# The down adapter's first product in four 32-column tiles, its partial sums added by the second product's contraction

## What was changed

The four column groups of 32 no longer hold high, low, high, high of the same m. Each quarter q of the output's rows takes another m (m = 4 half + q), with a matmul of 32 columns for each of high x high, low x high and high x low. `za_ps` then holds four partial sums over m, one per quarter. The second product contracts over all 128 rows, and so adds the four partial sums; for this `zds` and `bd_blk` hold a full high and a full low part each, and the second product is three matmuls instead of one. There are 24 matmuls of 32 columns in place of 16 of 128. `add_blk` is picked with one copy per slot instead of two.

```diff
--- before.py
+++ after.py
@@ -145,11 +145,11 @@
 
         x0 = sb("x0", [P, GRP, T])
         agu_blk = sb("agu_blk", [P, KT, 4, SLOTS, RANK], f16)
-        add_blk = sb("add_blk", [P, MF, 4, SLOTS, RANK], f16)
+        add_blk = sb("add_blk", [P, MF, 2, SLOTS, RANK], f16)
         bgu_got = sb("bgu_got", [P, 2, FF])
         bd_got = sb("bd_got", [P, T])
         bgu_blk = sb("bgu_blk", [P, 2, MF, P], f16)
-        bd_blk = sb("bd_blk", [P, T], f16)
+        bd_blk = sb("bd_blk", [P, 2, T], f16)
         got0 = sb("got0", [P, GRP, C])
         w1_tab = sb("w1_tab", [P, NAD, C])
         mat0, mat1 = sb("mat0", [P, GRP, C]), sb("mat1", [P, GRP, C])
@@ -169,7 +169,7 @@
         hf = sb("hf", [P, 2, BLK])
         hs = sb("hs", [P, 2, MF, BLK], f16)
         zdf = sb("zdf", [P, BLK])
-        zds = sb("zds", [P, BLK], f16)
+        zds = sb("zds", [P, 2, BLK], f16)
         x3f = sb("x3f", [P, KT, BLK])
         x3s = sb("x3s", [P, 2, KT, BLK], f16)
         z3f = sb("z3f", [P, BLK])
@@ -531,12 +531,16 @@
                     mix1(j + 1)
                 if first:
                     pe.wait_ge(s_lo_pool, 1)
-                pe.wait_ge(s_dblk, 4 * (j + 1))
-                for m in range(MF):
-                    pe.wait_ge(hlo_done, 8 * j + m + 1)
-                    for h in range(2):
-                        last = nc.tensor.matmul(za_ps[:], add_blk[:, m].rearrange("p q s r -> p (q s r)"),
-                                                hs[:, h, m], start=m + h == 0, stop=m + h == MF)
+                pe.wait_ge(s_dblk, 2 * (j + 1))
+                for half in range(2):
+                    for a, h in ((0, 0), (1, 0), (0, 1)):
+                        for q in range(4):
+                            m = 4 * half + q
+                            if a == 0 and h == 0:
+                                pe.wait_ge(hlo_done, 8 * j + m + 1)
+                            last = nc.tensor.matmul(za_ps[q * Q:(q + 1) * Q, :],
+                                                    add_blk[:, m, a].rearrange("p s r -> p (s r)"), hs[:, h, m],
+                                                    start=half + a + h == 0, stop=half + h == 2)
                 last.then_inc(pe_zd, 1)
                 if last_block:
                     pe.wait_ge(y_done, 2 * j)
@@ -550,8 +554,8 @@
                     if c == 0:
                         pe.wait_ge(zdlo_done, j + 1)
                         pe.wait_ge(s_bdlo, j + 1)
-                    nc.tensor.matmul(pair_ps[c][:], bd_blk[:, cut], zds[:], start=False, stop=True
-                                     ).then_inc(pe_d, 1)
+                    three(pair_ps[c][:], bd_blk[:, 0, cut], bd_blk[:, 1, cut], zds[:, 0], zds[:, 1],
+                          False, True).then_inc(pe_d, 1)
 
 
             pe.wait_ge(s_zero, 1)
@@ -674,7 +678,7 @@
                     if m == 4 and not first:
                         y_copy(j - 1)
                     if m == 5:
-                        half(bd_blk[:], bd_got[:], WS).then_inc(s_bdhi, 1)
+                        half(bd_blk[:, 0], bd_got[:], WS).then_inc(s_bdhi, 1)
                     if m == 2 and not last_block:
                         x0_hi(j + 1)
                     if m == 5 and not last_block:
@@ -683,7 +687,7 @@
                 if not last_block:
                     x2_hi(j + 1)
                 act.wait_ge(zdf_done, j + 1)
-                half(zds[:], zdf[:]).then_inc(zdhi_done, 1)
+                half(zds[:, 0], zdf[:]).then_inc(zdhi_done, 1)
                 if not last_block:
                     b_hi(j + 1)
                 for c in range(KT):
@@ -836,9 +840,7 @@
                                               src.rearrange("p n k u h r -> p (n k u h) r")).then_inc(done, 1)
                     else:
                         src = src.rearrange("p n m h r -> p (n m) h r")
-                        nc.vector.tensor_copy(blk[:, :, 0:2, s, :], src).then_inc(done, 1)
-                        nc.vector.tensor_copy(blk[:, :, 2:4, s, :], src[:, :, 0:1, :].to_broadcast([P, MF, 2, RANK])
-                                              ).then_inc(done, 1)
+                        nc.vector.tensor_copy(blk[:, :, :, s, :], src).then_inc(done, 1)
 
             def h_lo(j, m):
                 dve.wait_ge(hhi_done, 8 * j + m + 1)
@@ -884,7 +886,7 @@
                         pick(ad0, add, add_blk, s_dblk)
                     if m == 6:
                         dve.wait_ge(s_bdhi, j + 1)
-                        lo(bd_blk[3 * Q:], bd_got[3 * Q:], bd_blk[3 * Q:], WS).then_inc(s_bdlo, 1)
+                        lo(bd_blk[:, 1], bd_got[:], bd_blk[:, 0], WS).then_inc(s_bdlo, 1)
                     if m == 6 and not last_block:
                         biases(dve, j + 1, ad)
                     if m == 3 and first:
@@ -914,7 +916,7 @@
                 nc.vector.tensor_tensor(tokens(zdf[:]), tokens(za_ps[:]), by_batch(mask2, j), ALU.mult
                                         ).then_inc(zdf_done, 1)
                 dve.wait_ge(zdhi_done, j + 1)
-                lo(zds[2 * Q:3 * Q], zdf[2 * Q:3 * Q], zds[2 * Q:3 * Q]).then_inc(zdlo_done, 1)
+                lo(zds[:, 1], zdf[:], zds[:, 0]).then_inc(zdlo_done, 1)
                 if not last_block:
                     pick(ad, agu, agu_blk, s_ablk)
                     pick(ad, add, add_blk, s_dblk)
```

## The program it belongs to

```python
def _lora_linear(x, W, A, B, adapter_indices):
    base = jnp.einsum('bsd,df->bsf', x, W)
    Ai = A[adapter_indices]            # down: [1024, 16] per batch
    Bi = B[adapter_indices]            # down: [16, 256] per batch
    lora = jnp.einsum('bsr,brf->bsf', jnp.einsum('bsd,bdr->bsr', x, Ai), Bi)
    return base + lora
...
x = x + _L0_cond_ref(x, itok_B_1_198, L0_cond_weights)
x = x + _L1_cond_ref(x, itok_B_0_7, L1_cond_weights, fside_8xS_0)
gate = _lora_linear(x, Wg, Ag, Bg, itok_B_0_7)
up = _lora_linear(x, Wu, Au, Bu, itok_B_0_7)
x = x + _lora_linear(silu(gate) * up, Wd, Ad, Bd, itok_B_0_7)
x = x + _L3_cond_ref(x, ...)           # again a matrix with adapters
```

## The kernel as it stood

| what | value |
|---|---|
| median time of 3 runs | 453.31 us |
| span of the profiled execution | 451.5 us |
| TensorE busy (matmuls) | 398.9 us, 88% |
| TensorE weight loads | 201.3 us, 45% |
| VectorE busy | 318.8 us, 71% |
| ScalarE busy | 195.1 us, 43% |
| GpSimd busy | 160.7 us, 36% |
| chain that ended last, by engine | PE 67%, DVE 18%, issue 5%, ACTq 4% |
| adapter's first product (line 538) | 128 matmuls, 379 ns each, busy 29.1 us |
| weight loads of the down product that waited for VectorE's x2f | 7 times, 4.5 us in all |
| in the last block, start of that product and of the down product | 424.46 and 427.91 us |

### One profiled run, no edit

How to read it: one execution, slowest core, us unless ns; L and a number is a source line. 1 busy time by engine, 2 the same in 40 slices (tenths; PEclk the granted TensorE clock), 3 DMA queues, 4 the chain that set the end, 5 groups by cost and what they waited for, 6 DMA issues and landing times.

```text
span 451.5 us, 6306 instructions
## 1 busy us (share of the span) xinstructions
PE 398.9 (88%) x2122; PEld 201.3 (45%) x2122; DVE 318.8 (71%) x651; ACT 195.1 (43%) x295; POOL 160.7 (36%) x175
## 2 busy tenths in 40 slices
PE   0048559899999999999999999999999999999993
PEld 0014234434554446544654465445554465446442
DVE  6787989986769666975688577767697569753521
ACT  0193416353443464345445345544434644453311
POOL 3375921374005630365016700661056303400402
PEclk9986959899999999999999999999999999999998
DMA  7840100031003110221004100411031102200101
GB/s 192 242 143 18 35 1 1 1 110 47 1 2 116 39 48 0 62 90 52 0 0 151 41 12 0 139 28 36 0 116 39 48 0 56 95 1 0 48 0 46
DMA packets 17299, 23.22 MB, mean 51 GB/s; under 512 B 10056, under 2 KB 12360, under 8 KB 17160
## 3 DMA queue, kind: packets, MB, share of 16 engines
q0 software_dynamic: 6688, 18.10, 12.9%
q1 hardware_dynamic: 1816, 3.54, 2.2%
q10 hardware_dynamic: 8784, 1.44, 1.9%
HBM read 18.88 MB, written 4.19 MB: 51 GB/s over the span
## 4 chain that ended last, share of the span: by engine, by line
PE 67%; DVE 18%; issue 5%; ACTq 4%; ACT 2%; DVEq 1%; POOL 1%
PE bank L394 19%; PE bank L396 19%; PE bank L395 19%; PE bank L538 3%; PE bank L492 3%; DVE diag L736 2%; ACTq L593 2%; DVE hf L862 2%; PE bank L494 2%; DVE hs L722 2%; DVE bgu_blk L723 2%; PE bank L477 1%; DVE diag L722 1%; DVE x2f L782 1%; DVE wgu L723 1%
## 5 line engine op out<-in xcount | busy, mean ns | idle before, releaser
L394 PE MATMUL bank<-x2s,wgu 128*128 128x512 f16 x256 | 97.4, 380 | 2.3 <-DVE hf L862 2.0
L396 PE MATMUL bank<-x2s,wgu 128*128 128x512 f16 x256 | 97.3, 380 | 0.0
L395 PE MATMUL bank<-x2s,wgu 128*128 128x512 f16 x256 | 97.3, 380 | 0.0
L663 ACT ACTIVATE silu<-bank 128x512 f32<-128x512 f32 x64 | 38.1, 595 | 114.5 <-PE bank L492 114.4
L862 DVE SCALAR_TENSOR_TENSOR hf<-bank,silu 128x512 f32<-128x512 f32 x64 | 44.1, 690 | 42.2 <-ACT silu L663 31.9
L366 POOL COPY rows_b_blk<-rows_b 128x1 uint32 (+1 forms) x7 | 3.9, 551 | 148.9 <-issue 148.9
L338 POOL DMA_INDIRECT out_x<-y,rows_out x31 | 31.3, 1009 | 57.4 <-ACT y L585 43.9
L394 PE MATMUL bank<-hs,wdd 128*128 128x512 f16 x128 | 48.6, 380 | 1.1 <-DVE x2f L782 0.9
L395 PE MATMUL bank<-hs,wdd 128*128 128x512 f16 x128 | 48.5, 379 | 0.0
L396 PE MATMUL bank<-hs,wdd 128*128 128x512 f16 x128 | 48.5, 379 | 0.0
L585 ACT ACTIVATE hs<-hf 128x512 f16<-128x512 f32 x64 | 39.9, 624 | 15.0 <-DVE hf L862 14.4
(11 more groups left out here) (200 smaller groups left out, 718.6 us busy)
## 6 DMA issues: line engine op xcount, KB each, us to landing
wgu_raw<-in_L_cond_Wg SPq DMA_DIRECT2D x2, 512.0 KB, 7.0
wgu_raw<-in_L_cond_Wu SPq DMA_DIRECT2D x2, 512.0 KB, 10.9
wd_raw<-in_L_cond_Wd SPq DMA_DIRECT2D x1, 1024.0 KB, 12.7
ad_raw<-in_L_cond_Ad ACTq DMA_DIRECT2D x1, 512.0 KB, 17.5
out_x<-y,rows_out POOLq DMA_INDIRECT x31, 2.4
got<-in_L_cond_weights,rows_blk POOLq DMA_INDIRECT x28, 2.4
x<-in_x,rows_blk POOLq DMA_INDIRECT x28, 2.8
y<-in_L_cond_W ACTq DMA_DIRECT2D x1, 256.0 KB, 5.4
```

The source lines that it names most:

```text
L394: nc.tensor.matmul(ps, whi, vhi, start=start, stop=False)
L395: nc.tensor.matmul(ps, wlo, vhi, start=False, stop=False)
L396: return nc.tensor.matmul(ps, whi, vlo, start=False, stop=stop)
L663: nc.scalar.activation(silu[:, m % 2], gate_ps[m % 2][:], ACT.Silu, scale=INV).then_inc(silu_done, 1)
```

## On the chip

The kernel needs nearly the same time, 0.46% more.

After the change the kernel takes 454.79 us (median of 8 runs, 453.57 to 456.16) against 452.70 us before in the runs that go with it: a ratio of 1.0046, 95% interval 1.0024 to 1.0068. That is +2.1 us, between +1.1 and +3.1.

What follows compares the result with a forecast made beforehand. VectorE was taken to bound the kernel where the change acts, with TensorE busy 88%. Seven boundaries at 0.28 us (2.0) plus 0.86 - 0.2 in the last block gave +2.6 us, 455.9 us, range 453.5 to 461.

Steps and rivals of the forecast that it cites:

- The tiles run side by side, but their gain falls into a wait: First product, each block: 1.3 us instead of 3.45, but the 2.1 us gained falls into the down product's x2f wait.
- Even without that wait most of the 2.1 us is out of reach: First product's second half: needs the last hs low part, ready at 189.5, so it ends near 190.2.
- The cost of the second product: Second product, each block: 0.86 us more; 0.58 absorbed at the boundary, 0.28 left, and 0.86 in the last block.
- The missed term: Block boundary: VectorE's chain there was to hardly move; no gain from it was in the sum.
- The removed copies bring nothing: VectorE: the removed add_blk copies lie in front of a wait for ScalarE and bring nothing.
- The tiles were to give 0.2 us there: Last block, no x2f wait: the down product was to start at 427.6 to 427.8 instead of 427.91, 0.2 us sooner.
- TensorE's clock did not fall: In front of the first product's second half: new idle time of 1.6 us might cost TensorE's clock; no chance given.

## Afterwards

### Why the prediction was right, and where its terms were off

The forecast was 455.9 us from 453.3, +2.6 us, slower; measured was +2.1 us (1.1 to 3.1).

**Main cause.** The kernel is slower because the adapter's second product went from one matmul to three, and the shorter first product gives nothing back. With the second product cut to one matmul the changed kernel takes 0.9954 of the time before instead of 1.0046, 4.2 us less, and the old kernel with three matmuls there takes 1.0111, 5.0 us more. With the first product put back to sixteen full-width matmuls the changed kernel takes 1.0044, the same as with tiles.

**The tiles run side by side, but their gain falls into a wait: right.** The forecast said that the tiles save 2.1 us of TensorE's time in each block, and that the down product behind them cannot start sooner. Eight of the tiles' matmuls start in two steps of 0.216 us, so four run at once. Yet the down product writes the banks that VectorE is still copying into x2f, and counted from the start of the mixing step (24 small matmuls in front of the product), it starts after 4.76 us with tiles and after 4.80 without. The two limits nearly coincide: without tiles TensorE's sixteen matmuls end last, 0.04 us after x2f would have let the down product go, and the profile shows no wait of TensorE anywhere in the loop; with tiles it is x2f that ends last. With the first half of the down product in an idle bank the wait is gone, it starts after 4.31 us, and only then do tiles pay: 0.9973 with them, 1.0031 without. The Trainium skill, "TensorEngine Tiling (Array Packing)", section "Tiling Modes", puts a drain at each change of tiling mode. The trace agrees, and the drain is small: the last mixing matmul starts at 185.53 and the first tile at 185.68, 0.15 us apart, where the untiled product comes 0.05 us behind it.

**Even without that wait most of the 2.1 us is out of reach: right.** hs, the input of the product, comes in eight parts, and VectorE writes the low float16 part of each. The second half of the tiles needs the last of these, which is ready at 186.27 + 1.47 = 187.74, 2.06 us after the product's start; the nine matmuls left then take 0.82 us. Of the sixteen full-width matmuls only the last two need that part, and eleven have started before it is ready. So without tiles the down product starts 190.88 - 189.58 = 1.30 us after that part, and with tiles and an idle bank 188.38 - 187.57 = 0.81 us after it: 0.49 of the 2.1 us can be won.

**The cost of the second product: the right mechanism, its size too low.** The forecast put it at 7 x 0.28 + 0.86 = 2.8 us. It lengthens the stretch from the down product to the next block by 0.87 us (0.86 forecast). At the block's boundary 0.58 of it was to vanish into the time in which TensorE stood idle for VectorE's zu. That was read off one block, where the gap is 0.59; over blocks 1 to 6 it is 0.53 on average, and with the three matmuls in the old kernel the period rises by 0.34 us. In the first stretch, from the first gate adapter matmul to block 1, nothing is absorbed (+0.88 us). By its trace the second product alone costs 3.6 us, by the two timed comparisons 4.2 and 5.0.

**The missed term.** The forecast said that VectorE's chain would hardly move. It moved by 0.24 us a block, through one instruction, the low part of bd_blk. On partitions 96 to 127 it waited for the end of the instruction before it (232.51 + 0.68 = 233.19, start 233.23) and held up the next one until its own end (233.65, start 233.68). On all 128 partitions it starts at 231.64 before the end of its forerunner at 231.72. The Trainium skill, "VectorE: DVE Perf Modes", section "Two Vector instructions with no wait between them", says that an instruction whose start quadrant differs from the last one's is held until the earlier ones are finished; these rows agree. They do not separate the start from the number of partitions, since both changed together. VectorE's queue runs without a pause from this instruction to x2f, and the gather of the next block's adapter rows waits for it too (it begins 0.23 us after the instruction's end in both traces), so the 0.24 us shorten both ways to the block's boundary. The cleanest measure is between kernels with three matmuls in the second product, in which TensorE no longer waits at the boundary: the old kernel with the narrow low part has a period of 48.49 us, the changed one 48.25, and the changed one without tiles 48.27. The old kernel with that single instruction widened took 0.998 of its time (0.9953 to 1.0006), an interval that still holds no change, with a period 0.39 us shorter in its trace. The 0.15 us beyond 0.24 may be the spread of the old kernel, whose periods differ by 0.6 us within one trace; that is not shown.

**The removed copies bring nothing: in keeping with the trace.** The forecast said that the copies of add_blk that fall away lie in front of a wait for ScalarE. VectorE's wait for ScalarE's bgu_blk grew from 7.9 to 10.3 us over seven blocks, as it would if their time went there. No run takes the copies away alone.

**The sum as the profiles show it.** The second product adds 0.34 a block and VectorE gives back 0.24; the profiles have +0.10 in each of six periods (48.15 to 48.25). The last block has no boundary to absorb anything: from the down product to the end it takes 451.9 - 427.49 = 24.41 us against 451.5 - 427.91 = 23.59, +0.82. The tiles were to give 0.2 us there and gave 0.04, since the last nine matmuls need 0.82 us after the low part and not the forecast 0.45 to 0.65. The first stretch, from the first gate adapter matmul to block 1, took 44.29 us against 43.91, +0.38. The last one, from block 7's first product on, took 58.39 against 57.72, +0.67. Together 6 x 0.10 + 0.38 + 0.67 = 1.7 us.

**How much of the hit was luck.** The direction and the mechanism were forecast; that the size came so close owes something to two errors that cancel. The second product cost 4.2 to 5.0 us by the timed runs where 2.8 were forecast, and the rest of the change gave 2.1 us (0.9 to 3.3) where 0.2 were.

**TensorE's clock did not fall.** The tiles brought new idle time in front of the second half of the product, 6.9 us over 16 waits, and the forecast named its effect on the clock as a risk. The granted clock read 1.00, the level of 2.4 GHz, from 90 to 393 us in both kernels, and its mean over the whole execution was 0.974 against 0.970 before.

**What stays open.** The old kernel with three matmuls was 5.0 us slower by the timed runs (3.5 to 6.5), by its trace 3.6. The profiled execution of the old kernel took 1.4 us more than the median of its runs, which would account for the gap; that it does is not shown. The split of the 2.1 us between periods, first and last stretch rests on one trace of each kernel.

### What to carry to other kernels

Ask first what the instruction behind a product waits for: four times the rate on a product is worth nothing while its successor waits for a bank that another engine is emptying, and added matmuls are paid wherever no wait absorbs them. Look for the same place in several blocks before taking an idle gap as room for new work: in the kernel before, the one at the boundary ran from 0.22 to 0.55 us. And when a change widens an operand from a quarter of the partitions to all, look at the starts of its neighbours, not at its duration.

### What the runs showed of the hardware

- Four 32-column tiles with 512 moving columns run at the rate of one full matmul for all four: eight matmuls in 0.44 us. Going from full-width to tiles cost 0.10 us.
- A VectorE instruction on partitions 96 to 127 between two that start at partition 0 cost 0.12 us in front of it and 0.12 us behind it; its duration was 0.42 us on 32 partitions and on 128 alike.
- Where TensorE never waits in the loop the blocks are even: with the first product untiled and the second in three, the last five of the six periods lie at 48.23 to 48.24 us. In the kernel before, where TensorE waits at the boundary for VectorE's zu, the periods run from 47.96 to 48.56 us.
